# One program for attention, recount, W1 product and both graph convolutions; column sums by products with ones

## What was changed

The blocks of attention, recount, W1 product, first and second convolution become one block: each engine runs through its own programs of the five stages without a barrier, and semaphores order what has to be ordered.

- The recount flag is read once by each engine, by TensorE before the last two groups of the last attention tile; the degrees are summed one tile earlier, and the factors of the rows are made before VectorE's last tile. The buffers of the recount move so that they can live beside the rest.
- W1 products use four banks instead of two, are written out one after the other (no loop), and start behind the last counts. The last tile's exponentials and column additions are woven into the high and low parts of the first W1 tiles.
- The column sums are 30 products of one column each, `acc` block by ones, placed behind the W1 product of tile 10. The transposes and the reductions are gone.
- The jump over the low counts stands before the last source of an aggregation instead of behind the first.
- The first aggregation takes its sources in two steps. At the end of the first convolution, the first two aggregations of the second convolution are begun and cut up between the last transposes and W2 products; both are completed together at the end, and the loop goes on from tile 2.
- W2 and the last weight are loaded when the last W1 product is done.

```diff
+                scores_and_counts(T - 1, 1, range(NG - 2))
                 flag = must_recount(pe)
+                scores_and_counts(T - 1, 1, range(NG - 2, NG))
+                with pe.If(flag > 0):
+                    pe.wait_ge(att_wout, T * WPT + WB)
...
+                def y1_multiply(t):
+
+                    if t < 2:
+                        pe.wait_ge(att_sc, T * NG + SB - 1 + t)
+                    elif t < Y1_RING:
+                        pe.wait_ge(att_wout, T * WPT + WB)
+                    else:
+                        pe.wait_ge(y1_low, t + 1 - Y1_RING)
+                    split_product(pe, ps[:, 2 + t % Y1_RING, :], xparts, slice(t * P, (t + 1) * P), w12parts
+                                  ).then_inc(y1_product, 1)
+
+                for t in range(T):
+                    y1_multiply(t)
+                    if t == Y1_COLUMNS:
+                        pe.wait_ge(att_acc, T + 2)
+                        for i in range(T):
+                            n = min(P, N - i * P)
+                            ins = pe.matmul(ps[0:n, 6, i:i + 1], acc[:, i * P:i * P + n], ones[:], start=True, stop=True)
+                        ins.then_inc(att_col, 1)
+
+                def first_agg():
+
+                    pe.wait_ge(conv1_c[0], 16)
+                    pe.wait_ge(y1_low, T - 2)
+                    add_sources(pe, y1, 0, range(T - 2))
+                    pe.wait_ge(y1_low, T)
+                    add_sources(pe, y1, 0, range(T - 2, T - 1))
+                    add_low_counts(pe, y1, 0, 0, flag, conv1_low)
+                    add_last_source(pe, y1, 0).then_inc(conv1_agg, 1)
...
+                FILL = 6
                 pe.sem_inc(conv2_z, 2)
-                with pe.Fori(0, T // 2) as i:
+                pe.wait_ge(conv2_c[0], 16)
+                pe.wait_ge(conv1_z, T + 1)
+                pe.wait_ge(conv1_y2l, T - 1)
+                add_sources(pe, y2, 0, range(T - 3))
+                pe.wait_ge(conv1_y2l, T)
+                add_sources(pe, y2, 0, range(T - 3, T - 2))
+                turn(T - 2, 0)
+                pe.wait_ge(conv2_c[1], 16)
+                pe.wait_ge(conv1_z, T + 2)
+                add_sources(pe, y2, 1, range(0, FILL))
+                turn(T - 1, 1)
+                add_sources(pe, y2, 1, range(FILL, 2 * FILL))
+                multiply(T - 2, 0)
+                add_sources(pe, y2, 1, range(2 * FILL, 3 * FILL))
+                multiply(T - 1, 1)
+                add_sources(pe, y2, 1, range(3 * FILL, T - 2))
+                pe.wait_ge(conv1_y2l, T + 2)
+                for b in range(2):
+                    add_sources(pe, y2, b, range(T - 2, T - 1))
+                    add_low_counts(pe, y2, b, b, flag, conv2_low)
+                    add_last_source(pe, y2, b).then_inc(conv2_agg, 1)
+                with pe.Fori(0, LOOPS) as i:
                     for b in range(2):
-                        pe.wait_ge(conv2_c[b], i * 16 + 16)
-                        pe.wait_ge(conv2_z, i * 2 + (b + 1))
-                        aggregate(pe, y2, i * 2 + b, b, flag, conv2_low).then_inc(conv2_agg, 1)
+                        pe.wait_ge(conv2_c[b], i * 16 + 32)
+                        pe.wait_ge(conv2_z, i * 2 + (b + 3))
+                        aggregate(pe, y2, i * 2 + (b + 2), b, flag, conv2_low).then_inc(conv2_agg, 1)
...
+                def y1_high_part(t):
+                    act.wait_ge(y1_product, t + 1)
+                    if t == Y1_BEHIND:
+                        for b in range(2):
+                            act.wait_ge(att_stored[b], T // 2 * 48)
+                    high_rows(act, y1, t, ps[:, 2 + t % Y1_RING, :], f_y1).then_inc(y1_high, 1)
+
+                exponentials(T - 1, 1, 0)
+                y1_high_part(0)
+                exponentials(T - 1, 1, 1)
+                exponentials(T - 1, 1, 2)
+                y1_high_part(1)
+                exponentials(T - 1, 1, 3)
+                for t in range(2, T):
+                    y1_high_part(t)
...
+                for t in range(T):
+                    dve.wait_ge(y1_high, t + 1)
+                    low_rows(dve, y1, t, ps[:, 2 + t % Y1_RING, :], f_y1).then_inc(y1_low, 1)
+                    if 1 <= t <= NQ:
+                        add_columns(T - 1, 1, t - 1)
+                    if t == Y1_COLUMNS + 1:
+                        link(dve.memset(cs[:], 0.0))
+                        dve.wait_ge(att_col, 1)
+                        dve.tensor_copy(cs[:, 0:T - 1], ps[:, 6, 0:T - 1])
...
+                sp.wait_ge(att_acc, T + 1)
+                first_counts(sp, conv1_c, 0)
+                sp.wait_ge(att_acc, T + 2)
+                first_counts(sp, conv1_c, 1)
+                sp.wait_ge(y1_product, T)
+                sp.dma_start(w2raw, w["W2"].rearrange("(k p) n -> p k n", p=P)).then_inc(w2_loaded, 16)
+                sp.dma_start(wfraw, w["Wf"].rearrange("(k p) n -> p k n", p=P)).then_inc(wf_loaded, 16)
+                load_counts(sp, flag, conv1_c, conv1_low, conv1_agg)
+                for b in range(2):
+                    sp.wait_ge(conv1_agg, T - 1 + b)
+                    first_counts(sp, conv2_c, b)
+                load_counts(sp, flag, conv2_c, conv2_low, conv2_agg)
```

More of the change, by code:

```diff
@@ L821, in row_factors @@
                 link(nc.vector.tensor_scalar(f[:], dinv[:], c(a), None, ALU.mult))
+        CHP = CH + 1
+        CB = NP // 8
+        assert CHP % 2 == 0
+        etables = regionB[:, 0:3 * CHP].rearrange("p (v c) -> p v c", v=3)
+        SRC_TILE, SRC_LOW, DST = range(3)
+        at = 3 * CHP
+        colwide = regionB[:, at:at + NP]
+        at += NP
+        countf = regionB[:, at:at + NP]
+        at += NP
+        widehot = regionB[:, at:at + NP].bitcast(F16).rearrange("p (b n) -> p b n", b=2)
@@ new lines, in gps_layer_kernel, with first_counts @@
+        y1_product = sem("y1_product")
+        y1_high = sem("y1_high_part")
+        y1_low = sem("y1_low_part")
+        Y1_RING = 4
+        Y1_BEHIND = 5
+        Y1_COLUMNS = 10
+        conv1_c = [sem(f"conv1_counts_loaded{b}") for b in range(2)]
+        conv2_c = [sem(f"conv2_counts_loaded{b}") for b in range(2)]
+        cbuf = z32(0, NP).bitcast(F16).rearrange("p (b t n) -> p b t n", b=2, t=T)
+        def first_counts(sp, loaded, b):
+            sp.dma_start(cbuf[:, b].rearrange("p t n -> p (t n)"), counts_dram[b]).then_inc(loaded[b], 16)
@@ new lines, in pair_of, with load_counts, low_counts @@
+        def pair_of(at):
+            return z32(at, 2 * D).rearrange("p (b n) -> p b n", b=2)
+        zbuf = pair_of(3840)
+        clow = z32(8960, NP // 2).bitcast(F16).rearrange("p (t n) -> p t n", t=T)
+        def load_counts(sp, flag, loaded, low_loaded, used):
+            def low_counts(t):
+                with sp.If(flag > 0):
+                    sp.dma_start(clow.rearrange("p t n -> p (t n)"),
+                                 low_counts_dram[bass.ds(t, 1)].rearrange("t p n -> (t p) n")).then_inc(low_loaded, 16)
+            low_counts(0)
+            with sp.Fori(0, LOOPS) as i:
+                for b in range(2):
+                    sp.wait_ge(used, i * 2 + (b + 1))
+                    sp.dma_start(cbuf[:, b].rearrange("p t n -> p (t n)"),
+                                 counts_dram[bass.ds(i * 2 + (b + 2), 1)].rearrange("t p n -> (t p) n")
+                                 ).then_inc(loaded[b], 16)
+                    low_counts(i * 2 + (b + 1))
+            sp.wait_ge(used, T - 1)
+            low_counts(T - 1)
@@ new lines, in add_sources, with add_low_counts @@
+        def add_sources(pe, y, b, sources):
+            for i in sources:
+                for h in range(2):
+                    pe.matmul(ps[:, b, :], cbuf[:, b, i, :], y[:, i, h, :], start=(i == 0 and h == 0), stop=False)
+        def add_low_counts(pe, y, t, b, flag, low_loaded):
+            with pe.If(flag > 0):
+                pe.wait_ge(low_loaded, t * 16 + 16)
+                for i in range(T - 1):
+                    for h in range(2):
+                        pe.matmul(ps[:, b, :], clow[:, i, :], y[:, i, h, :], start=False, stop=False)
+                pe.matmul(ps[:, b, :], clow[0:UP + LAST, T - 1, :], y[0:UP + LAST, T - 1, 0, :], start=False, stop=False)
@@ new lines, in add_last_source, with aggregate, late_weight @@
+        def add_last_source(pe, y, b):
+            return pe.matmul(ps[:, b, :], cbuf[0:UP + LAST, b, T - 1, :], y[0:UP + LAST, T - 1, 0, :], start=False, stop=True)
+        def aggregate(pe, y, t, b, flag, low_loaded):
+            add_sources(pe, y, b, range(T - 1))
+            add_low_counts(pe, y, t, b, flag, low_loaded)
+            return add_last_source(pe, y, b)
+        def late_weight(i):
+            at = T * D - (i + 1) * K * D
+            return regionA[:, at:at + K * D].rearrange("p (k n) -> p k n", k=K)
@@ new lines, in gps_layer_kernel @@
+        w2raw, wfraw, wtmp, wpow = (late_weight(i) for i in range(4))
+        w2_loaded = sem("w2_loaded")
+        wf_loaded = sem("last_weight_loaded")
```

(173 more changed lines are left out.)

479 lines of the change are left out of this document (120 added, 359 removed).

## What the kernel has to compute

```python
xn = layernorm(x)
def gcn_conv(x, W, b, src, dst):           # self loops are added once more inside
    xw = x @ W
    deg = segment_sum(1, d); dinv = rsqrt(deg)
    return segment_sum(dinv[s] * dinv[d] * xw[s], d) + b
# graph branch
h = gelu(layer_norm(gcn_conv(xn, W1, b1), gamma1, beta1))
h = layer_norm(gcn_conv(h, W2, b2), gamma2, beta2)
g = gelu(h + xn)
# mixing branch
q, k, v = xn @ Wq + bq, xn @ Wk + bk, xn @ Wv + bv
att = softmax(q @ k.T, axis=-1)
att = att / (1e-9 + att.sum(axis=1, keepdims=True))   # per column
out = (v * att.sum(axis=1)[..., None]) @ Wo + bo
m = relu(batchnorm(out)) + xn
x = x + g + m
out = x + fp8_product(layernorm(x), weight)
```

## The kernel as it stood

| what | value |
|---|---|
| median of 3 runs | 2003.94 us (2001.76 to 2004.1) |
| profiled execution, its own time | 2004.21 us |
| profiled execution, its span | 2002.5 us |
| granted TensorE clock, mean over the span | 0.973 |
| TensorE busy | 1855.8 us (93%) |
| VectorE busy | 1346.3 us (67%) |
| ScalarE busy | 820.2 us (41%) |
| GpSimd busy | 632.5 us (32%) |

### Profiler output for the unedited kernel

How to read it: one execution, slowest core, us unless ns; L and a number is a source line. 1 busy time by engine, 2 the same in 40 slices (tenths; PEclk the granted TensorE clock), 3 DMA queues, 4 the chain that set the end, 5 groups by cost and what they waited for, 6 DMA issues and landing times. The chain is left out here.

```text
span 2002.5 us, 35770 instructions
## 1 busy us (share of the span) xinstructions
PE 1855.8 (93%) x11575; PEld 946.6 (47%) x11580; DVE 1346.3 (67%) x3620; ACT 820.2 (41%) x2166; POOL 632.5 (32%) x817
## 2 busy tenths in 40 slices
PE   7577799999999999997899999999998999999954
PEld 4333465555555655554344444444443444444422
DVE  5799689999999999998224333333332666666687
ACT  2322488888888888886220111111110000000046
POOL 3055455555555555562000000000000222222224
PEclk9699899999999999998999999999998999999989
DMA  7044111111111111111111211111211333333379
GB/s 242 25 128 129 35 41 49 52 41 41 41 41 42 41 57 45 41 41 40 40 43 61 77 59 59 59 59 63 75 59 61 114 117 120 116 114 116 117 204 122
DMA packets 57000, 151.41 MB, mean 76 GB/s; under 512 B 15808, under 2 KB 15936, under 8 KB 56880
## 3 DMA queue, kind: packets, MB, share of 16 engines
q1 hardware_dynamic: 39136, 116.96, 16.5%
q10 hardware_dynamic: 12672, 23.07, 3.8%
q0 software_dynamic: 5072, 9.87, 3.4%
HBM read 96.78 MB, written 53.10 MB: 75 GB/s over the span
## 5 line engine op out<-in xcount | busy, mean ns | idle before, releaser
L844 PE MATMUL ps<-regionA,regionZ 128*128 128x512 f16 (+1 forms) x2880 | 608.5, 361 | 2.4 <-DVE regionZ L1045 2.1
L969 POOL TENSOR_SCALAR regionB<-col,regionB 128x128 f16<-128x128 f16 x480 | 364.2, 770 | 261.8 <-PE ps L855 258.6
L844 PEld LDWEIGHTS ps<-regionA,regionZ 128*128 128x128 f16 x2880 | 257.6, 98 | 251.2 <-issue 1.7
L1404 PE MATMUL ps<-regionA,regionZ 128*128 128x512 f16 x1710 | 375.4, 380 | 0.0
L1404 PE MATMUL ps<-regionB,regionZ 128*128 128x512 f16 x1710 | 375.2, 380 | 0.0
L1404 PEld LDWEIGHTS ps<-regionA,regionZ 128*128 128x128 f16 x1710 | 167.5, 98 | 203.2 <-issue 2.2
L1404 PEld LDWEIGHTS ps<-regionB,regionZ 128*128 128x128 f16 x1710 | 167.6, 98 | 199.7 <-issue 1.9
L1024 DVE TENSOR_SCALAR regionB<-col,regionB 128x128 f16<-128x128 f16 x960 | 223.2, 273 | 0.0
L926 ACT CAST regionB<-ps 128x240 f16<-128x240 f32 x480 | 170.9, 356 | 103.0 <-PE ps L855 99.4
L1489 DVE SCALAR_TENSOR_TENSOR regionZ<-ps,f_z,rows 128x512 f32<-128x512 f32 x30 | 22.5, 751 | 280.1 <-PE ps L1405 280.1
L1021 DVE TENSOR_TENSOR regionB<-col,regionB 128x240 f16<-128x240 f16 x480 | 201.6, 420 | 0.3 <-issue 0.3
(11 more groups left out here) (245 smaller groups left out, 2042.2 us busy)
## 6 DMA issues: line engine op xcount, KB each, us to landing
regionZ<-counts_dram SPq DMA_DIRECT2D x60, 960.0 KB, 4.7
counts_dram<-regionB SPq DMA_DIRECT2D x30, 928.0 KB, 3.7
regionZ<-in_x ACTq DMA_DIRECT2D x58, 256.0 KB, 2.7
mix_dram<-regionZ SPq DMA_DIRECT2D x30, 256.0 KB, 2.0
regionZ<-mix_dram ACTq DMA_DIRECT2D x30, 256.0 KB, 2.9
out<-regionB SPq DMA_DIRECT2D x30, 256.0 KB, 3.1
out<-regionZ POOLq DMA_DIRECT2D x30, 256.0 KB, 4.9
regionA<-in_W SPq DMA_DIRECT2D x3, 1024.0 KB, 14.2
```

What stands on the lines that cost most here:

```text
L844: ins = pe.matmul(ps[:, 2 + g % SB, 0:n], gparts[:, b, l, k, :], xparts[:, r, k, a:a + n], start=(k == 0 and l == 0 and r == 0), stop=(k = ...
L969: ins = pool.tensor_scalar(lowhot[:, u % RING, q], col16[:, 0:P], column(low, t, u, q), None, ALU.is_equal)
L1404: pe.matmul(ps[:, b, :], cbuf[:, b, i, :], y[:, i, h, :], start=False, stop=False)
```

## Forecast, written ahead of the run

TensorE was taken to bound the kernel, so its standstill and vanishing work at the three joints losing barriers count: 17 + 4.5 + 6 = 27.5 us off 2003.9, so 1976 us, range 1964 to 1990 us.

## On the chip

The kernel now needs 1.2% less time.

The changed kernel takes 1979.67 us (median of 4 runs, 1978.85 to 1980.16) against 2003.01 us for the kernel before beside it: 23.3 us less, a ratio of 0.9883 with a 95% interval of 0.9866 to 0.99. The profiled execution has a span of 1977.1 us at a granted TensorE clock of 0.977, TensorE is busy for 1853.3 us of it (94%), VectorE for 1342.6 us, ScalarE for 821.0 us and GpSimd for 629.2 us. So the engines do nearly the same work as before; what is gone is time in which TensorE stood still.

What follows compares the result with a forecast made beforehand.

Steps and rivals of the forecast that it cites:

- From attention to W1: Joint of attention and W1 products: TensorE's waits and transposes go, column products and flag read come on; net 17 us off.
- The column products: Attention to W1: 30 one-column f32 products new on the path, about 3.5 us, going by 3.6 us for 32 in the preparation.
- The flag read and the jump: Attention to W1: reading the recount flag with its jump adds 3 us; stalls and clock falls would end at 2010 us (slower 0.04).
- From W1 to the first convolution: Joint of W1 and first convolution: first aggregation starts right behind the products, about 4.5 us come back.
- From the first to the second convolution: Joint of the two convolutions: partial aggregations fill some 12 us of waits, 6 us taken off for the count load; net 6 us.
- a new wait on the counts: Joint of the convolutions: both count buffers come free together, third aggregation waits for a 4.7 us load; 6 us taken off.
- the barriers themselves: Not in the prediction; the experiments' rival C: the gain comes from the barriers that are gone, order counts little; no chance given.

## Afterwards

### Why the prediction was right, and which of its terms was off

The prediction was 1976 us (1964 to 1990), and the kernel took 1979.67 us, 23.3 us less than before. The direction and the range held. The main cause of the gain is the joint of attention and the W1 product: TensorE no longer stands still there, since the W1 products need nothing of the last column additions and now run beside them. With only that order put back, and the barrier still left out, the kernel took 1993.67 us, 14.0 us more, and TensorE waited 12.28 us again for the additions. That the time came within 4 us of the forecast owes something to luck: two prices at that joint were wrong, by 8 us and by 3 us, in opposite directions.

**From attention to W1: 17 us were forecast, 12.9 us came.** The forecast took off the wait of 12.3 us, the transposes of 5.3 us, the wait of 5.0 us at the barrier and 1.5 us of slow clock, 24.1 us, and put on 3.5 us for the column products and 3 us for the flag read and its jump, which is 17.6 us, written as 17. The first part is right: the gap of 23.0 us is gone, as are the 1.8 us by which the W1 stage was slow behind it (79.5 us before for what takes 77.7 us at full clock). The two prices are both wrong.

- *The column products were the mis-sized term: 3.5 us forecast, 11.3 us by the trace, 12.0 us by the times.* Leaving out 29 of the 30 products brought the kernel to 1967.69 us. The forecast failed in two steps. First, it read 32 records of one-column f32 products in the preparation as 32 products. The loops at that line make 16; each f32 product is two records with two weight loads. At 3.6 us for 16 products, 30 of them would have been 6.8 us. Second, it took the full clock. Spread in pairs over 15 tiles, the same 30 products cost 5.4 us in the trace, the clock stayed at 1.00, and the kernel took 1973.92 us. In one block the clock falls to half within the block and is still at half behind it: 5.8 us more by the times. The Trainium skill's page "TensorE: Matmul & The Clock Gate" (LDWEIGHTS) puts a load of 128 weight columns at 128 / 1.2 = 107 ns, an estimate of 6.4 us for 60 loads; the trace has less, 0.36 us for four strewn records, which is 90 ns each.
- *The flag read and the jump were forecast at 3 us and cost nothing.* From start to start, the scores behind the read come 0.23 us after the counts ahead of it, and the first W1 product 0.22 us after the last counts, as elsewhere in attention. The Trainium skill's page "Runtime: NRT & Kernel Launch" (Instruction fetch mechanics) says that a taken branch to a page that isn't at hand stalls the fetch of instructions; on TensorE the trace shows no stall at either place, and whether the target of this jump was at hand no run shows.

**From W1 to the first convolution: 4.5 us were forecast, about 4.6 us came.** TensorE waited 3.17 us at the barrier, and the first aggregation took 14.1 us instead of 12.7 us at a slow clock. Both are gone. This is read from the two traces; no run puts this joint back alone.

**From the first to the second convolution: 6 us were forecast, 6.6 us came; the balance holds, and what filling the waits is worth by itself stays open.** The lead of TensorE, by which it starts the same work earlier than in the kernel before, grows from 17.4 to 24.0 us here. The forecast had 12 us of waits, now filled with the first two aggregations of the second convolution, less 6 us for a new wait on the counts, since both aggregations end at the same moment and free both buffers together. The traces show 13 us lost at this joint before (8.0 us of waits and some 5 us of matmuls at half clock) and 7.0 us in the changed kernel (4.69 us of wait for the counts and 2.3 us of half clock). But with the old order and no barrier the kernel took 1982.24 us, only 2.6 us more, and the joint lost 8.7 us in its profile. Most of what had come back there without filling any wait is half clock (3.5 us of 4.4 us), and half clock behind such waits isn't steady: one product behind a wait of 2.82 us took 4.19 to 4.44 us in five profiles and 2.75 us in the sixth. So filling the waits gains about 2 us by the profile of that run, and would gain some 5 us, an estimate, if the clock fell as often as in the kernel before.

**The sum.** 12.9 + 4.6 + 6.6 = 24.1 us, against 24.0 us by which the feed-forward stage starts earlier in the trace, and 23.3 us by the times. The forecast's 27.5 us were too much by the price of the column block (8 us), less the 3 us put on for the flag read and some 1.5 us of small rests.

**The rival "the barriers themselves".** At attention's end it does not explain the gain: without the barrier but in the old order, the stretch from the last counts to the first W1 product is 25.4 us, longer than the 23.0 us before, because the column products take 12.7 us there and the transposes took 5.3 us. What the barrier alone cost with the transposes kept, no run shows. Between the W1 products and the first convolution the 4.6 us are the wait at the barrier and the slow clock behind it, but no run parts the barrier from the first aggregation's sources, which are now taken in two steps. At the joint of the two convolutions the share of the barrier stays open, as said.

### What to carry to other kernels

Where an engine that bounds the time stands still between two stages, look for work of the next stage that doesn't need the last results, and put that in the gap: at attention's end this order was worth 14.0 us. Then ask what the moved work will wait for in its turn, as two aggregations that end together here wait 4.69 us for counts. Before a price is taken from a group of rows, divide by the operations that the source makes and not by the records, and ask at which clock they ran. Products of one column were better strewn among long ones than put in a block here: 5.4 us strewn and 11.3 us in one piece, by the traces. And a difference of 1 or 2 us between single profiles, behind a wait, may be the clock in that profile and not the change, as the 4.31 us and 2.75 us of one product show.

### What the runs showed of the hardware

That the granted clock falls in a stretch where the profile shows TensorE busy without a pause was not expected. In the block of one-column f32 products both the matmuls and the weight loads are recorded as busy 1.00, and the clock goes from 1.00 to 0.50 within it and comes back only behind it, while W1 products of 512 columns run (0.54 in the stretch from 975 us). With the same products started at half clock, after a wait of 12.28 us, 60 records took 12.7 us and the clock was 0.50 to their end. In the kernel before, the 30 transposes of 128 columns stood at that place, behind the same wait, and the clock came back to 1.00 while they ran. The last stretch within the column products of the old order without the barrier, then one within the transposes of the kernel before:

```profile
952.00:956.00 4.00, 4.00 (x20) 4.00 (x20) 0.00 (x0) 0.00 (x0) 0.00 (x0) 0.50 0.00 0
950.00:951.00 1.00, 1.00 (x11) 1.00 (x10) 1.00 (x2) 0.00 (x0) 0.00 (x0) 1.00 0.00 0
```

With four records of them between two sets of twelve matmuls of 512 columns the clock stayed at 1.00. In the preparation 40 such records in a row (54.05 to 58.57 us) also ran at 1.00 to their end, so the rows that the forecast took its price from gave no sign of the fall. The Trainium skill's page "TensorE: Matmul & The Clock Gate" (Part 1: The HAM clock gate) ties the slow clock to an engine that is not busy; here the profile's busy share alone doesn't tell which of the two levels is granted.
